# Setup of a vision-tower kernel: taps laid out on their bands, a new order of loads, high parts of the weights made in the mixer

## What was changed

The host lays the filter taps out as finished band and edge-band matrices, and the kernel loads these in place of shift matrices and single taps. VectorE no longer assembles them; it only splits them into high and low parts, and does so ahead of its copies of the constants. ScalarE's queue issues the weight loads once the image has landed. The halo's six copies are issued three by SyncE and three by ScalarE. The four high parts of the weights are made by ScalarE at the start of the mixer, and VectorE's low parts wait for them one by one. In the mixer's loop nothing else changes.

```diff
@@ setup_block, SyncE and ScalarE
             load_image(sp, m, x, 0)
-            sp.dma_start(c_a[:, :], consts[:, 0:1024]).then_inc(s_const, 16)
-            sp.dma_start(c_b[:, 0:K_END - 1024], consts[:, 1024:K_END]).then_inc(s_const, 16)
-            sp.wait_ge(s_zero, 2)
-            sp.dma_start(tapb, taps.rearrange("(o n) -> o n", o=1).to_broadcast([P, 18])).then_inc(s_const, 16)
-            for q in range(3):
-                sp.dma_start(etap[32 * q:32 * q + 3, :], edge_taps).then_inc(s_const, 16)
+            sp.dma_start(bandf, band_taps).then_inc(s_taps, 16)
+            sp.dma_start(edgef, edge_taps).then_inc(s_taps, 16)
+            sp.dma_start(c_a[:, 0:K_END], consts).then_inc(s_const, 16)
...
             sp.wait_ge(s_yl, 1)
-            copy_halo(sp, m)
+            copy_halo(sp, m, (0,))
             load_image(sp, m, x, 1)
...
         def _(act):
+            act.wait_ge(s_x, 16)
             for i, (a, b) in enumerate(parts):
-                act.dma_start(wstage[i][:, 0:b - a], w_in[:, a:b]).then_inc(s_wi, 16)
-            act.dma_start(wstage_o, w_out).then_inc(s_wi, 16)
-
-            act.wait_ge(s_x, 16)
+                act.dma_start(wstage[i][:, 0:b - a], w_in[:, a:b]).then_inc(m["s_wi"], 16)
+            act.dma_start(wstage_o, w_out).then_inc(m["s_wi"], 16)
             nc.scalar.activation(m["greyf"], m["ximg"][:, 0], ACT.Copy, scale=GRAY[0]).then_inc(s_g0, 1)
             act.wait_ge(s_grey, 1)
...
             nc.scalar.activation(m["grey"][0][:, :, 1:W + 1], m["greyf"], ACT.Copy, scale=S_G).then_inc(s_yh, 1)
-            act.wait_ge(s_wi, 64)
-            for i, (a, b) in enumerate(parts):
-                nc.scalar.activation(wi_flat[0][:, a:b], wstage[i][:, 0:b - a], ACT.Copy, scale=S_W).then_inc(s_hi, 1)
-            nc.scalar.activation(wo_flat[0], wstage_o, ACT.Copy, scale=S_W).then_inc(s_hi, 1)
+            act.wait_ge(s_yl, 1)
+            copy_halo(act, m, (1,))
@@ setup_block, VectorE
-            dve.wait_ge(s_const, 144)
+            dve.wait_ge(s_taps, 32)
+            nc.vector.tensor_scalar(band[0], bandf, S_T, None, ALU.mult).then_inc(s_band, 1)
+            nc.vector.tensor_scalar(edge[0:96], edgef[0:96], S_T, None, ALU.mult).then_inc(s_edge, 1)
+            dve.wait_ge(s_band, 1)
+            nc.vector.scalar_tensor_tensor(band[1], bandf, S_T, band[0], ALU.mult, ALU.subtract).then_inc(s_band, 1)
+            dve.wait_ge(s_edge, 1)
+            nc.vector.scalar_tensor_tensor(edge[64:96], edgef[64:96], S_T, edge[64:96], ALU.mult, ALU.subtract).then_inc(s_edge, 1)
+            dve.wait_ge(s_const, 64)
             nc.vector.tensor_copy(m["ident"], c_a[:, K_ID:K_ID + P]).then_inc(s_zero, 1)
...
-            for ch in range(2):
-                for dx in range(3):
-                    for dy in range(3):
-                        tap = tapb[:, ch * 9 + dy * 3 + dx:ch * 9 + dy * 3 + dx + 1]
-                        shift = c_a[:, K_S + dy * P:K_S + (dy + 1) * P]
-                        if dy == 0:
-                            nc.vector.tensor_scalar(bandf[:, ch, dx, :], shift, tap, None, ALU.mult).then_inc(s_band, 1)
-                        else:
-                            dve.wait_ge(s_band, n)
-                            nc.vector.scalar_tensor_tensor(bandf[:, ch, dx, :], shift, tap, bandf[:, ch, dx, :],
-                                                           ALU.mult, ALU.add).then_inc(s_band, 1)
...
-            nc.vector.memset(m["edge_band"], 0.0).then_inc(s_edge, 1)
-            nc.vector.tensor_scalar(etap_hi[0:67, :], etap[0:67, :], S_T, None, ALU.mult).then_inc(s_edge, 1)
...
-                    if q < 2:
-                        nc.vector.tensor_copy(o, etap_hi[rows, cols]).then_inc(s_edge, 1)
-                    else:
-                        nc.vector.scalar_tensor_tensor(o, etap[rows, cols], S_T, etap_hi[rows, cols], ALU.mult,
-                                                       ALU.subtract).then_inc(s_edge, 1)
...
+        m["hi_parts"] = [(wi_flat[0][:, a:b], wstage[i][:, 0:b - a]) for i, (a, b) in enumerate(parts)]
+        m["hi_parts"].append((wo_flat[0], wstage_o))
@@ mixer_block, ScalarE
+            act.wait_ge(m["s_wi"], 64)
+            for hi, w32 in m["hi_parts"]:
+                A(hi, w32, ACT.Copy, scale=S_W).then_inc(m["s_hi"], 1)
             program(act, dict(grey=grey, split=split, conv=conv, h0=h0, uT=uT, w=w, pa=pa, pb=pb, pc=pc, px=px, cg=cg, z0=z(0),
@@ mixer_block, VectorE
-            for lo, w32, hi in m["low_parts"]:
+            for n, (lo, w32, hi) in enumerate(m["low_parts"]):
+                dve.wait_ge(m["s_hi"], n + 1)
                 STT(lo, w32, S_W, hi, ALU.mult, ALU.subtract).then_inc(s_lo, 1)
@@ host
+def _band_taps(taps):
+
+    c = np.zeros((P, 2, 3, P), np.float32)
+    i = np.arange(P)
+    for dy in range(3):
+        rows = i[(i + dy - 1 >= 0) & (i + dy - 1 < P)]
+        c[rows + dy - 1, :, :, rows] = taps[:, 0, dy, :]
+    return c.reshape(P, -1)
+
+
+def _edge_taps(taps):
+
+    c = np.zeros((P, 2, 2, P), np.float32)
+    for q in range(3):
+        c[32 * q:32 * q + 3, 0, :, P - 1] = taps[:, 0, 2, :].T
+        c[32 * q:32 * q + 3, 1, :, 0] = taps[:, 0, 0, :].T
+    return c.reshape(P, -1)
```

More of the change, by code:

```diff
@@ L45 @@
 WI = C_M + NM
-K_ID, K_UP, K_UNI, K_S, K_IO, K_TI, K_PH, K_TOK, K_END = 0, 128, 384, 512, 896, 904, 1032, 1160, 1192
+K_ID, K_UP, K_UNI, K_IO, K_TI, K_PH, K_TOK, K_END = 0, 128, 384, 512, 520, 648, 776, 808
 GRAY = (0.2989, 0.587, 0.114)
@@ L82, in take, with build @@
         raise MemoryError(f"no room for {cols * 2} bytes: {[x[0].shape[1] - x[1] for x in self.areas]}")
-def build(nc, x, consts, taps, edge_taps, w_in, w_out, bias_row, d_row, w_gate, w_ffn, slot_init, out):
+def build(nc, x, consts, band_taps, edge_taps, w_in, w_out, bias_row, d_row, w_gate, w_ffn, slot_init, out):
     root = ExitStack()
@@ L115, in build @@
             "image_in", "halo_in", "grey_red", "grey_green", "grey_done", "grey_hi", "grey_lo")]
-        m["s_lo"] = root.enter_context(nc.semaphore("mixer_weights_lo"))
+        m["s_wi"], m["s_hi"], m["s_lo"] = (root.enter_context(nc.semaphore(n)) for n in (
+            "mixer_weights_in", "mixer_weights_hi", "mixer_weights_lo"))
         m["s_xtile"] = [root.enter_context(nc.semaphore(f"x_tile_in{r}")) for r in range(2)]
-        setup_block(nc, m, x, consts, taps, edge_taps, w_in, w_out, bias_row, d_row, w_gate)
+        setup_block(nc, m, x, consts, band_taps, edge_taps, w_in, w_out, bias_row, d_row, w_gate)
         mixer_block(nc, m, x, w_ffn)
@@ L145, in mixer_memory @@
     m["d_row"] = a.take(NH, F32)
-    m["edge_taps_hi"] = a.take(4, F16)
     m["zero"] = a.take(W, F32)
@@ L181, in mixer_memory, with setup_block @@
     m["cumc"] = [small(NH) for _ in range(2)]
-def setup_block(nc, m, x, consts, taps, edge_taps, w_in, w_out, bias_row, d_row, w_gate):
+def setup_block(nc, m, x, consts, band_taps, edge_taps, w_in, w_out, bias_row, d_row, w_gate):
     with ExitStack() as ctx:
         sem = lambda n: ctx.enter_context(nc.semaphore(n))
-        s_const, s_wi, s_hi, s_zero = (sem(n) for n in (
-            "consts_in", "weights_in", "weights_hi", "zeros_and_consts_built"))
+        s_const, s_taps, s_zero = sem("consts_in"), sem("taps_in"), sem("zeros_and_consts_built")
         s_x, s_halo, s_g0, s_g1, s_grey, s_yh, s_yl = m["grey_sems"]
@@ L194, in setup_block @@
         c_a = flat(m["bt"][0])
-        c_b = flat(m["ct"][0])
         wstage = [flat(m["xs"][0]), flat(m["xs"][1]), flat(m["xin"][0])]
         wstage_o = flat(m["sz"][0])
[L198 to L201, removed]
+        bandf = flat(m["og"])[:, 0:6 * P]
+        edgef = flat(m["sz"][1])[:, 0:4 * P]
+        band = [b.rearrange("p c d n -> p (c d n)") for b in m["band"]]
+        edge = m["edge_band"].rearrange("p m c n -> p (m c n)")
         zero = m["zero"]
@@ L227, in _ @@
         def _(act):
+            act.wait_ge(s_x, 16)
             for i, (a, b) in enumerate(parts):
-                act.dma_start(wstage[i][:, 0:b - a], w_in[:, a:b]).then_inc(s_wi, 16)
-            act.dma_start(wstage_o, w_out).then_inc(s_wi, 16)
-            act.wait_ge(s_x, 16)
+                act.dma_start(wstage[i][:, 0:b - a], w_in[:, a:b]).then_inc(m["s_wi"], 16)
+            act.dma_start(wstage_o, w_out).then_inc(m["s_wi"], 16)
             nc.scalar.activation(m["greyf"], m["ximg"][:, 0], ACT.Copy, scale=GRAY[0]).then_inc(s_g0, 1)
             act.wait_ge(s_grey, 1)
-            act.wait_ge(s_zero, 4)
+            act.wait_ge(s_zero, 3)
             nc.scalar.activation(m["grey"][0][:, :, 1:W + 1], m["greyf"], ACT.Copy, scale=S_G).then_inc(s_yh, 1)
-            act.wait_ge(s_wi, 64)
-            for i, (a, b) in enumerate(parts):
-                nc.scalar.activation(wi_flat[0][:, a:b], wstage[i][:, 0:b - a], ACT.Copy, scale=S_W).then_inc(s_hi, 1)
-            nc.scalar.activation(wo_flat[0], wstage_o, ACT.Copy, scale=S_W).then_inc(s_hi, 1)
+            act.wait_ge(s_yl, 1)
+            copy_halo(act, m, (1,))
```

(38 more changed lines are left out.)

## The computation

```python
def reference(x, scharr, w_in, w_out, dt_bias, D, shared_w1, ...):   # x: (16, 3, 256, 256) f32
    # stage 1: grey image, two 3x3 edge filters, mean of their absolute values
    gray = jnp.einsum('bchw,c->bhw', x, w)[:, None]
    edges = jax.lax.conv_general_dilated(gray, scharr, window_strides=(1, 1), padding='SAME',
                                         dimension_numbers=('NCHW', 'OIHW', 'NCHW'))
    h = jnp.sqrt(jnp.square(edges)).sum(axis=1) / 2          # (16, 256, 256)
    # stage 2: mixer (a selective state space layer), d_model 256, 8 heads, 256 tokens an image
    h = h + attn(layernorm(h), w_in, w_out, dt_bias, D)
    # stage 3: a shared expert and 8 routed experts, top 2, hidden 1024
    return h + ffn(layernorm(h), ...)
```

## Where the time went without the edit

| what | value |
|---|---|
| median of 3 runs | 1276.44 us (1273.25 to 1277.43) |
| profiled execution: time / span | 1277.25 us / 1275.5 us |
| TensorE matmul busy | 1166.7 us, 91% of the span |
| VectorE / ScalarE busy | 777.3 us (61%) / 711.1 us (56%) |
| granted TensorE clock, mean | 0.945 |
| first image: DMA issued / first grey operation starts | 0.81 us / 8.47 us |
| second image: issued | 16.34 us |
| DMA issues of the weights on ScalarE's queue | 0.80 to 2.96 us |
| ScalarE's table load | 2.99 us, 1.28 us long |

### Its profile

The page is one execution under the profiler, slowest core; times in us unless marked ns, Lnnn a source line. Parts: engine busy times, 40 slices in busy tenths (PEclk is TensorE's granted clock), DMA queues, the critical chain, the costliest instruction groups (busy, mean ns, idle before and its releaser), DMA issues. The chain is left out here.

```text
span 1275.5 us, 29036 instructions
## 1 busy us (share of the span) xinstructions
PE 1166.7 (91%) x9822; PEld 999.1 (78%) x9823; DVE 777.3 (61%) x1483; ACT 711.1 (56%) x1320; POOL 498.5 (39%) x531
## 2 busy tenths in 40 slices
PE   2698998898988898899788999999999999999998
PEld 1477777777777777777667999899999989999997
DVE  5578888888878878887747663344433333333332
ACT  2566655767655667666435774454544444444543
POOL 0333334333434423342303775154444444444421
PEclk9888888998888989988869999999999999999999
DMA  5121122221022222112222552133222222333325
GB/s 171 42 59 33 44 75 76 76 74 54 22 72 74 74 74 74 35 41 67 67 92 76 199 198 81 47 50 49 46 46 47 47 48 47 49 49 49 58 43 165
DMA packets 61987, 88.97 MB, mean 70 GB/s; under 512 B 8882, under 2 KB 52578, under 8 KB 61874
## 3 DMA queue, kind: packets, MB, share of 16 engines
q1 hardware_dynamic: 44290, 65.64, 15.9%
q0 software_dynamic: 17072, 20.61, 10.3%
q10 hardware_dynamic: 576, 2.09, 0.5%
HBM read 56.41 MB, written 26.88 MB: 65 GB/s over the span
## 5 line engine op out<-in xcount | busy, mean ns | idle before, releaser
L331 PE MATMUL bank<-scratch,ffn_lo 128*128 128x256 f16 x1008 | 277.1, 275 | 0.0
L1397 ACT ACTIVATE scratch<-bank 128x512 f32<-128x512 f32 x220 | 130.8, 595 | 262.3 <-PE bank L331 245.0
L1449 DVE SCALAR_TENSOR_TENSOR scratch<-scratch 128x512 f16<-128x512 f32 x220 | 152.2, 695 | 173.2 <-ACT scratch L1402 173.2
L329 PE MATMUL bank<-scratch,ffn_hi 128*128 128x256 f16 x880 | 241.4, 274 | 6.3 <-DVE scratch L1442 6.2
L329 PE MATMUL bank<-ffn_hi,scratch 128*128 (+1 forms) x880 | 239.9, 273 | 4.5 <-DVE scratch L1457 4.5
L330 PE MATMUL bank<-scratch,ffn_hi 128*128 128x256 f16 x880 | 241.3, 274 | 0.0
L331 PE MATMUL bank<-ffn_hi,scratch 128*128 (+1 forms) x880 | 239.9, 273 | 0.0
L330 PE MATMUL bank<-ffn_lo,scratch 128*128 (+1 forms) x880 | 239.9, 273 | 0.0
L1358 POOL DMA_INDIRECT h_sum<-scratch x78 | 125.6, 1610 | 207.0 <-DVE scratch L1464 195.1
L329 PE MATMUL bank<-scratch 128*128 128x256 f16 (+3 forms) x512 | 153.8, 312 | 27.4 <-PEq L186 24.3
L330 PE MATMUL bank<-scratch 128*128 128x256 f16 (+3 forms) x512 | 154.1, 309 | 0.0
(11 more groups left out here) (222 smaller groups left out, 2564.5 us busy)
## 6 DMA issues: line engine op xcount, KB each, us to landing
scratch<-in_x SPq DMA_DIRECT2D x16, 768.0 KB, 5.9
scratch<-in_w_ffn SPq DMA_DIRECT2D x16, 640.0 KB, 5.3
ffn_lo<-in_w_ffn SPq DMA_DIRECT2D x16, 512.0 KB, 4.9
h_sum<-scratch SPq DMA_DIRECT2D x29, 256.0 KB, 3.1
ffn_hi<-ffn_hi SPq DMA_DIRECT2D x16, 448.0 KB, 6.2
x_rows<-scratch SPq DMA_DIRECT2D x16, 256.0 KB, 4.3
scratch<-x_rows SPq DMA_DIRECT2D x16, 256.0 KB
scratch<-h_sum SPq DMA_DIRECT2D x16, 256.0 KB, 2.8
```

The costliest lines, as they stand in the source:

```text
L329: pe.matmul(out, a[0], b[0], start=start, stop=False, skip_group_check=True)
L331: return pe.matmul(out, a[1], b[0], start=False, stop=stop, skip_group_check=True)
L1397: A(hs[n % 2], H[n][:, :], ACT.Silu, scale=inv1).then_inc(s_silu, 1)
L1449: STT(hT[r][1][:, c, :], hs[n % 2].rearrange("p (c t) -> p c t", c=2), S_FH, hT[r][0][:, c, :], ALU.mult, ALU.subtract).then_inc(s_hl, 1)
```

## Measured

Run time went down by 0.76%.

The changed kernel takes 1267.15 us (median of 6, 1261.94 to 1269.27) against 1277.18 us before in the same comparison (1273.25 to 1277.58). The ratio is 0.9924, 95% interval 0.9902 to 0.9946, so 6.9 to 12.5 us less. The forecast was 1270 us.

The account below looks back on a forecast made before the run. TensorE was taken to bound the kernel once the mixer runs, with VectorE ending the setup before it. The sum was 1276.4 - 6.6 (earlier first matmul) + 0.3 (given back) = 1270.1 us; predicted 1270 us, range 1265 to 1275.

Parts of the forecast that it names:

- Time from the setup comes off the end nearly one for one: Setup before the first matmul: nothing behind needs image or halo that late, so time saved shortens the total nearly equally.
- The grey chain comes 0.5 us later: Start of VectorE's setup chain: image about 2 us sooner, but ScalarE's four weight DMAs and perhaps table load come first.
- VectorE's chain gets 6.5 us shorter: Setup: 18 band steps and about 1.4 us of edge-band operations go; two operations of about 0.8 us replace them.
- first matmul near 17.7 us: End of the setup: TensorE's first matmul was to start 6.6 us sooner than the 24.33 us of before.
- The halo on two queues ends near 15 us: Setup: six halo issues, 4.33 us in a row, become two rows of three, ending about as early as VectorE.
- 0.3 us is given back by the high parts in the mixer: Mixer start: VectorE's low parts start 1 us later against the first matmul, delaying the sum of edges; about 0.3 us lost.
- The way to a slower kernel: Tap transfers and late weights delay setup 4 us, clock 0.4% lower costs 5 us: near 1279 us; chance of slower 0.04.

## Looking back

### Why the prediction was right, and where a term missed

**The cause.** The changed kernel is faster because its first matmul starts at 16.69 us in place of 24.33 us, 7.64 us sooner. VectorE's assembly of the band matrices had set the end of the setup, and every engine waits for that end. With the laid-out taps alone the kernel took 1269.9 us against 1275.5 us before, ratio 0.9952 (0.9932 to 0.9971), and its first matmul started 6.69 us sooner. With everything but the taps the start moved by 1.05 us and the ratio was 0.9987 (0.9971 to 1.0002), which is not clear of no change.

**Time from the setup comes off the end nearly one for one: right, as closely as the runs can tell.** With the changed kernel's setup lengthened by fills, so that TensorE started 1.76 us later than before the change, the time was 1.8 us above that of before (0.3 to 3.3).

**The grey chain comes 0.5 us later, since ScalarE's weight issues and table load now stand between the image and the first grey operation: right, but left out of the sum.** The halo was issued at 12.46 in place of 11.97 us. The image was there by 5.79 us in place of 8.47 us, 2.7 us sooner where about 2 us were expected. ScalarE's four issues ran from 5.79 to 7.63 us, then the table load took 1.28 us, and the first grey operation started at 8.96 us. The Trainium skill (ScalarE: Activation LUTs, "What ACT_TABLE_LOAD costs") gives about 1283 ns for the load itself, and this trace agrees with its 1.28 us. With the weights issued at once, the first grey operation started at 8.33 in place of 8.96 us, but VectorE then stood 0.74 us for the taps, and the first matmul was 0.21 us later. So image first and weights first are nearly the same here, in one execution of each.

**VectorE's chain gets 6.5 us shorter, first matmul near 17.7 us: the mis-sized term.** From the halo's issue to VectorE's last operation of the setup it was 11.89 us before and 3.75 us after, 8.1 us shorter. The operations were priced nearly well: the 18 band steps and the edge band's small ones took 5.94 + 1.44 us. The new edge splits were put at 0.8 us, for 128 columns a row; they run over 512 columns and added 1.06 us, so the operations together give 6.3 us. What was left out is a wait of 1.68 us, in which VectorE had stood for the last small load behind the constants (until 13.62 us). With the weights issued behind the image that load lands by about 9.2 us, and the wait is gone. With everything but the taps it vanished too, and the copies began at 12.58 us. With the taps alone and the weights issued first, the load was late again, but the splits ran in that time and left 0.69 us of waiting.

The 17.7 us are 24.33 us less 6.6 us. The 0.5 us by which the grey chain comes later are not in them; with these the forecast's own terms give 18.2 us. The missed wait takes off 1.7 us and the dearer splits give back 0.2 us, which comes to the 16.69 us measured. So the start was only 1.0 us off because the term left out of the sum hid part of the missed wait. That is luck.

**The halo on two queues ends near 15 us, about as early as VectorE: right, and needed.** The two rows of issues ended at 14.78 and 15.18 us, and VectorE a microsecond later, at 16.21 us. Issued by SyncE alone in the changed kernel, the halo put the first matmul at 17.98 us, 1.29 us later. The Trainium skill (DMA: Bandwidth & Descriptors, "Rules for kernel authors") says that spreading DMAs over several queues brings no bandwidth and only saves issue time. The trace agrees on the issue time: six issues in a row took 4.37 us, two rows of three took 2.32 and 2.72 us. No run here tests the bandwidth.

**0.3 us is given back by the high parts in the mixer: right locally, nothing at the end.** The first sum of edges came 5.45 us behind the first matmul, as against 5.16 us before; the transposes that follow came after 11.30 as against 11.33 us, so it had been absorbed. Two other kernels show where. With the taps alone, so with the high parts in the setup, and with everything but the taps, so with the high parts in the mixer, TensorE's first stretch, in which it runs at half pace, had the same length (3.58 us). The first sum came after 4.86 and 5.45 us, but the second after 7.06 and 7.03 us: it waits for TensorE's second half of the convolution, by way of ScalarE, and not for the low parts. Left in the setup of the changed kernel, the high parts would have cost 2.72 us of the start (19.41 us).

**The way to a slower kernel did not come.** The larger tap transfers and the late weights were feared to hold back the grey chain by 4 us, and the mixer's clock to settle 0.4% lower. The halo's issue moved by 0.49 us and the mean clock was 0.950 against 0.945.

**The total.** 1270 us were forecast and 1267.15 us measured. Of the 3 us, 1.0 us is the earlier start and 0.3 us the loss that did not last. The other 1.6 us are not explained by the change. In part they may lie in the few executions of the kernel before: its median was 1277.18 us in the six beside the changed kernel, but 1275.5 us in 15 and 1275.33 us in 17 executions beside the other kernels. Against these the changed kernel is 8.2 to 8.4 us faster, near the 7.64 us of its start. Those executions ran on two chips and at other times, so this comparison is rough.

The profiled pair gained 2.9 us more behind the first stages, all of it in the mixer, where steps took 36.5 to 36.9 us at a granted clock of 0.95 to 1.00 and mostly 37.6 to 37.7 us at 0.91. Such a gain does not need the change: the kernel before alone spread, in 15 executions on one chip, from a span of 1269.9 us at a mean clock of 0.951 to 1276.7 us at 0.939. The lengthened setup, in which a gain behind the start should have stayed, showed 0.0 us of it, give or take 1.5 us. Which steps get the full clock was not controlled by any run here, so that this share is chance is the likeliest reading, not a proof.

### What to carry to other kernels

Where one block must end before the next begins, list for every engine when it would end, not only the last one: here taking 8 us from VectorE paid in full only because SyncE's halo and ScalarE's conversions were shortened or moved too. Put back alone, the first cost 1.3 us of the start and the second, with the weights issued late, 2.7 us; with the halo, the conversions and the weights all as before, the start still came at 17.64 us, 0.95 us behind the 16.69 us of the full change. Count the waits inside the chain that is being shortened as well as its operations: a new order of loads can remove them, and work put ahead of them can fill them. Work that depends on weights alone can move behind the start of TensorE's first stage when that stage leaves its engines idle.

### What the runs showed of the hardware

TensorE's first matmuls ran at half pace though the profile lists a granted clock of 1.00 for that stretch: the starts of two 256-column matmuls in a row lay 0.21 us apart until 28.55 us before and 21.34 us after the change, then 0.11 us apart. So the two levels, 1.2 and 2.4 GHz, show in the spacing, and in both kernels TensorE had stood still since the start of the span.

How long this lasts differs from one profiled execution to the next. Over the kernel before, the changed kernel and the six with parts of the change, the stretch was 2.7 to 5.7 us long, and with it moved the second sum of edges, from 6.6 to 8.1 us behind the first matmul. A comparison of stages in the first microseconds has to allow for that.

A chain of fills, each waiting for the one before by a semaphore, took 1.19 us a link where the fill itself is 0.91 us long: 0.28 us of each link is the wait.
